# Stack copies in two halves of heads, later gathers, merged small matmuls, and expert tiles moved into the last sequence

## The diff under test

- The 24 stack copies of a sequence become 48, of 8 heads each, with two semaphores; q's and k's rows are ordered so that a half of the heads is a half of the partitions. Pass 1 waits for the first half before the first group of heads and for the second before the third group.
- In the bodies GpSimd starts the embedding gathers at step 24 instead of step 0, one sequence further ahead.
- The four transposes of a group's maxima become one, and the first block's four additions of the causal mask become one matmul over 512 columns.
- In the last body the output chain of the seventh sequence runs earlier (step numbers below), and its rows are routed at steps 28 to 31.
- The ring of tiles has 10 buffers, in the idle stack tiles of the other parity; the result is written over the tile in place; the loop over later tiles is unrolled.
- After the last body expert tiles begin between the first pieces of the eighth sequence's chain.

```diff
-    RT = 8
+    RT = 10
-        xin = vbuf[:, 0:RT * W].rearrange("p (u w) -> p u w", w=W)
+        spare = [pair[0].rearrange("p h s -> p (h s)").bitcast(F32) for pair in stacks]
+        xin = [spare[u % 2][:, u // 2 * W:(u // 2 + 1) * W] for u in range(RT)]
+        y = [row[:, D:2 * D] for row in xin]
...
-        def stack(engine, f, part, t):
+        def stack(engine, f, half, part, t, only=slice(None)):
...
-                        engine.dma_start(dst[r:TROWS:TROWS // PAIRS, :, :], parts[:, part, t, eo, :])\
+            heads = slice(half * HEADS // 2, (half + 1) * HEADS // 2)
+                engine.dma_start(dst[r:TROWS:TROWS // PAIRS, heads, :],
+                                 parts[half * P // 2:(half + 1) * P // 2, part, t, eo, :])\
+                    .then_inc(stacked[half].sem, 16)
...
-            sp.wait_ge(pv_done.sem, (B - 1) * pv_done.per)
-                if n == VN // W:
-                    sp.wait_ge(pv_done.sem, B * pv_done.per)
...
-                        if t == 0 and n.c < B:
-                            gather_start(n)
+                        if t == 24 and n.c + 1 < B:
+                            gather_start(n.plus(1))
...
             # GpSimd, after the last body
-                scatters(0, 8)
+                for n in range(14):
+                    scatter(n)
                 for i in range(T):
                     route(s, i)
-                scatters(8, NA)
+                for n in range(14, NT):
+                    scatter(n)
...
             # VectorE, in a body
-                        if t == 10:
-                            divide(b, G - 1, misc(5))
-                        if t in (20, 23):
-                            residual(s, t // 23)
+                        if t == (6 if last else 10):
+                            divide(b, G - 1, misc(4 if last else 5))
+                        if t in ((12, 14) if last else (20, 23)):
+                            residual(s, t // (14 if last else 23))
-                        if t == 37:
+                        if t == (24 if last else 37):
                             choose(s)
-                        if t == 39:
+                        if t == (26 if last else 39):
                             positions(s)
+                    if t == 30 and last:
+                        first_tiles()
...
             # TensorE
-                for i in range(T):
-                    mm = pe.transpose(view[:, i * P:(i + 1) * P],
-                                      mparts[:, g % 2, i, :, :].rearrange("p a h -> p (a h)"), idb[:, :])
+                pe.transpose(ps[0:MROWS * T * GROUP, bank, 0:P // 2].bitcast(BF16),
+                             mparts[:, g % 2, :, :, :].rearrange("p a h i -> p (a h i)"),
+                             idb[:, :]).then_inc(mt_ps.sem, 1)
...
-                if at == 0:
-                    pe.wait_ge(stacked.sem, stacked.at(s, stacked.per))
+                if k == 0 and g % 2 == 0:
+                    pe.wait_ge(stacked[g // 2].sem, stacked[g // 2].at(s, stacked[g // 2].per))
...
+                    if i == 0 and x_ == 0:
+                        pe.matmul(ps[:, bank, 0:n * P], idb[:, :], causal[:, :].unsqueeze(1).to_broadcast([P, n, P]),
+                                  start=True, stop=False)
...
             # TensorE, after the last body
+                turn_tile(0)
                 pv(s, G - 1, 2)
                 pv(s, G - 1, 3)
+                expert_tiles(0, 1)
                 turn_out(s, G - 1, misc(5))
+                expert_tiles(1, 3)
                 turn_rows(attn, misc(6), 0, aT_ps)
                 turn_rows(attn, misc(7), 1, aT_ps)
+                expert_tiles(3, 4)
                 for tile in range(T):
                     tokens_by(bT, wo, misc(10 + tile // 2), tile, wo_ps)
-                turn_tile((0, None), 0)
-                expert_tiles(0, 5)
+                expert_tiles(4, 10)
                 for c in range(C):
                     turn_rows(xn2, misc(16 + c), c, x2_ps)
-                expert_tiles(5, 6)
+                expert_tiles(10, 11)
                 gates(e)
-                expert_tiles(6, 8)
+                expert_tiles(11, 13)
                 ranks(e)
-                expert_tiles(8, NA)
+                expert_tiles(13, NA)
+                turn_tile(NA)
+                expert_tiles(NA, NT)
```

More of the change, by code:

```diff
@@ L210, in tower @@
         low = signal("low_parts", 2)
-        stacked = signal("stacked", 16 * 4 * len(TERMS))
+        stacked = [signal(f"stacked_half{x}", 16 * 4 * len(TERMS)) for x in range(2)]
         s1_ps = signal("scores_in_psum", A1)
@@ L288, in stack @@
             dst = (qs, ks)[t][f.parity]
[L289 to L292, removed]
-                        engine.dma_start(dst[r:TROWS:TROWS // PAIRS, :, :], parts[:, part, t, eo, :])\
[L294 to L305, removed]
+            heads = slice(half * HEADS // 2, (half + 1) * HEADS // 2)
+            rows = [(2 * n + eo, eo) for n, term in enumerate(TERMS) if term[t] == part for eo in range(2)]
+            for r, eo in rows[only]:
+                engine.dma_start(dst[r:TROWS:TROWS // PAIRS, heads, :],
+                                 parts[half * P // 2:(half + 1) * P // 2, part, t, eo, :])\
+                    .then_inc(stacked[half].sem, 16)
         def misc(m):
@@ L332, in start @@
                 sp.dma_start(wo[:], w_o).then_inc(consts2.sem, 16)
+                stack(sp, f, 0, 0, 0, slice(4, 6))
+                stack(sp, f, 0, 0, 1)
+                stack(sp, f, 0, 1, 0)
+                stack(sp, f, 0, 2, 1)
                 for part in range(3):
-                    stack(sp, f, part, 0)
+                    stack(sp, f, 1, part, 0)
                 max_rows(f, 0)
@@ L359, in body @@
                 if not last:
-                    stack(sp, f, 2, 0)
-                    stack(sp, f, 1, 1)
-                    stack(sp, f, 2, 1)
+                    stack(sp, f, 0, 2, 0)
+                    stack(sp, f, 0, 1, 1)
+                    stack(sp, f, 0, 2, 1)
+                    stack(sp, f, 1, 0, 0)
                 max_rows(s, 3)
                 if not last:
+                    for part, t in ((1, 0), (2, 0), (0, 1), (1, 1), (2, 1)):
+                        stack(sp, f, 1, part, t)
                     max_rows(f, 0)
@@ L368, in body, with load, end @@
                     sp.sem_inc(xr_free.sem, 1)
[L370 to L379, removed]
-            sp.wait_ge(pv_done.sem, (B - 1) * pv_done.per)
-            for n in range(NA):
-                if n == VN // W:
-                    sp.wait_ge(pv_done.sem, B * pv_done.per)
[L384 to L390, removed]
+            def load(n):
+                u = n % RT
+                row = sp.value_load(tiles[0:1, 0, n:n + 1], min_val=0, max_val=E * CAP)
+                if n >= RT:
+                    sp.wait_ge(y_out[u].sem, n // RT * 16)
+                sp.dma_start(xin[u], routed_rows[bass.ds(row, P), :]).then_inc(tile_in[u].sem, 16)
+            def end(s):
+                sp.wait_ge(ta_step.sem, N_TA)
+                for n in range(NA):
+                    load(n)
+                sp.wait_ge(routed.sem, B * routed.per)
+                sp.wait_ge(padded.sem, 16 * (E + 1))
+                sp.wait_ge(tb_step.sem, N_TB)
+                for n in range(NA, NT):
+                    load(n)
+                for u in range(RT):
+                    sp.wait_ge(y_out[u].sem, NT // RT * 16)
+            schedule(sp, start, body, end)
         @block.gpsimd
@@ L462, in start @@
                 f, n = s.plus(1), s.plus(2)
-                for m in (f, n):
+                for m in (f, n, n.plus(1)):
                     gather_start(m)
@@ L493, in body, with scatter @@
                             route(b, t - 41)
[L494 to L500, removed]
+                        if t == 43 and not last:
+                            route(b, 2)
+                            route(b, 3)
+                        if 28 <= t < 28 + T and last:
+                            route(b, t - 28)
+            def scatter(n):
+                u = n % RT
+                pool.wait_ge(y_rdy.sem, n + 1)
                 pool.sem_inc(waited.sem, 1)
                 nc.gpsimd.indirect_dma_start(
-                    out=out_rows, in_=y[:, u, :], in_offset=None,
-                    out_offset=bass.IndirectOffsetOnAxis(ap=xin[:, u, 2 * D:2 * D + 1].bitcast(U32), axis=0),
+                    out=out_rows, in_=y[u], in_offset=None,
+                    out_offset=bass.IndirectOffsetOnAxis(ap=xin[u][:, 2 * D:2 * D + 1].bitcast(U32), axis=0),
                     bounds_check=B * S - 1, oob_is_err=False).then_inc(y_out[u].sem, 16)
-            def scatters(a, b):
-                for n in range(a, b):
-                    scatter((n // RT, None), n % RT)
             def end(s):
-                scatters(0, 8)
+                for n in range(14):
+                    scatter(n)
                 for i in range(T):
                     route(s, i)
```

(78 more changed lines are left out.)

172 lines of the change are left out of this document (88 added, 84 removed).

## What the kernel has to compute

```python
h = one_hot(x) @ tok_weight                       # x: 8 sequences of 512 ids, rows of 256
# attention: 16 heads of 16, causal, rope on q and k
q, k, v = split(layernorm(h) @ W_qkv.T); q, k = rope(q), rope(k)
p = softmax(where(causal, q @ k.T / sqrt(16), -inf))
h = h + (p @ v) @ W_o.T
# one of 8 experts for each token
u = layernorm(h)
chosen = argmax(u @ gate_w.T)
out = h + u + expert_w[chosen] @ u
```

## The kernel as it stood

| what | before |
| --- | --- |
| time, median of 3 runs | 643.6 us (637.93 to 643.65) |
| the profiled execution: its own time, its span | 647.6 us, 645.5 us |
| TensorE matmuls busy | 542.6 us, 84% |
| VectorE, ScalarE, GpSimd busy | 442.8, 297.3, 328.9 us |
| mean granted TensorE clock | 0.933 of full speed |
| longest single wait of TensorE: pass 1 for the first stack copies | 20.0 us |
| TensorE's other waits for stack copies, three together | 1.0 us |
| TensorE's waits for the split maxima (10 times) | 17.4 us |

### One profiled run, no edit

How to read it: one execution, slowest core, us unless ns; L and a number is a source line. 1 busy time by engine, 2 the same in 40 slices (tenths; PEclk the granted TensorE clock), 3 DMA queues, 4 the chain that set the end, 5 groups by cost and what they waited for, 6 DMA issues and landing times.

```text
span 645.5 us, 12249 instructions
## 1 busy us (share of the span) xinstructions
PE 542.6 (84%) x3872; PEld 308.2 (48%) x3873; DVE 442.8 (69%) x1172; ACT 297.3 (46%) x553; POOL 328.9 (51%) x534
## 2 busy tenths in 40 slices
PE   0724879798998899899988998899989998886882
PEld 0312435344553555355545554455556453574661
DVE  3483878768987897689778967896778774454221
ACT  0020365447464654475555645564656555221220
POOL 4200484468347923882587258724752523337563
PEclk9975999799999998999998989898999998599997
DMA  4042332004101510141114011501240390277880
GB/s 126 8 134 61 140 121 79 1 10 138 62 22 56 162 37 35 57 152 34 67 49 157 4 67 48 159 3 68 67 132 2 100 118 3 85 238 232 249 249 19
DMA packets 45211, 57.32 MB, mean 89 GB/s; under 512 B 5713, under 2 KB 35952, under 8 KB 45016
## 3 DMA queue, kind: packets, MB, share of 16 engines
q1 hardware_dynamic: 37502, 40.94, 22.5%
q0 software_dynamic: 6016, 14.05, 5.9%
q10 hardware_dynamic: 1632, 1.57, 0.8%
HBM read 18.76 MB, written 16.07 MB: 54 GB/s over the span
## 4 chain that ended last, share of the span: by engine, by line
PE 50%; POOL 13%; issue 10%; DVE 9%; DMA 7%; ACT 3%; SPq 3%; ACTq 2%; POOLq 1%; DVEq 0%
PE ps L1103 10%; PE ps L1084 8%; PE ps L1067 7%; PE ps L1033 6%; POOL emb L412 3%; PE ps L1300 3%; DMA ks<-parts 3%; POOL routed_rows L456 3%; PE ps L1069 3%; SPq L293 3%; PE ps L1025 2%; PE ps L1050 2%; PE ps L1016 2%; DVE negm L730 2%; POOL probs L439 2%
## 5 line engine op out<-in xcount | busy, mean ns | idle before, releaser
L730 DVE TENSOR_REDUCE negm<-ps 128x1 f32<-128x384 f32 (+3 forms) x352 | 218.6, 636 | 85.6 <-PE ps L1069 84.2
L566 ACT ACTIVATE probs<-ps 128x512 f32<-128x512 f32 (+1 forms) x352 | 190.6, 556 | 150.2 <-PE ps L1084 127.8
L439 POOL TENSOR_SCALAR_AFFINE_SELECT probs<-probs 128x128 f32<-128x128 f32 (+2 forms) x352 | 120.8, 349 | 247.6 <-ACT probs L566 245.2
L1067 PE MATMUL ps<-ks,qs 96*128 96x384 bf16 (+3 forms) x512 | 142.1, 311 | 23.7 <-DMA ks<-parts 21.0
L1084 PE MATMUL ps<-qs,ks 99*128 99x256 bf16 (+3 forms) x512 | 130.7, 308 | 8.5 <-ACT probs L566 8.2
L1103 PE MATMUL ps<-probs,vbuf 128*32 128x512 f32 (+3 forms) x1024 | 103.7, 481 | 1.2 <-POOL probs L439 1.2
L1069 PE MATMUL ps<-causal,idb 128*128 128x128 bf16 x512 | 102.3, 225 | 0.0
L1084 PEld LDWEIGHTS ps<-qs,ks 99*128 99x128 bf16 x512 | 47.2, 100 | 79.0 <-issue 33.8
L1067 PEld LDWEIGHTS ps<-ks,qs 96*128 96x128 bf16 x512 | 50.7, 99 | 62.5 <-issue 36.0
L1025 PE MATMUL ps<-xnT,wqk 128*128 128x512 f32 x128 | 70.7, 646 | 2.7 <-DVE qk L723 2.0
L523 ACT ACTIVATE xnT<-ps 128x256 f32<-128x256 f32 (+1 forms) x56 | 24.9, 446 | 83.0 <-PE ps L1292 51.8
(11 more groups left out here) (95 smaller groups left out, 672.6 us busy)
## 6 DMA issues: line engine op xcount, KB each, us to landing
qs<-parts SPq DMA_DIRECT2D x96, 128.0 KB
ks<-parts SPq DMA_DIRECT2D x84, 128.0 KB
vbuf<-routed_rows SPq DMA_DIRECT2D x40, 258.0 KB, 3.5
routed_rows<-pad SPq DMA_DIRECT2D x9, 258.0 KB, 6.8
we<-in_w_exp SPq DMA_DIRECT2D x1, 2048.0 KB, 7.9
ks<-parts ACTq DMA_DIRECT2D x12, 128.0 KB
out<-probs,vbuf POOLq DMA_INDIRECT x40, 3.6
wqk<-in_w_qk SPq DMA_DIRECT2D x1, 512.0 KB, 3.7
```

The source lines that it names most:

```text
L439: nc.gpsimd.affine_select(out=v, in_=v, compare_op=ALU.is_ge, fill=zero, base=0, pattern=[[0, U2[k][2]], [1, P]], channel_multiplier=-1).t ...
L566: nc.scalar.activation(probs[:, n % RING, 0:w], ps[:, S2B + n % 2, 0:w], ACT.Exp, scale=HEAD_DIM ** -0.5).then_inc(exped.sem, 1)
L730: nc.vector.tensor_reduce(negm[:, g % 2, i, h0:h0 + n], ps[:, S1B + at % 3, 0:n * (i + 1) * P].rearrange("p (h w) -> p h w", h=n), AX.X, A ...
L1067: pe.matmul(ps[:, bank, x_ * w:(x_ + 1) * w], q[0:TROWS, hd, i * P:(i + 1) * P], kk[0:TROWS, hd, 0:w], start=True, stop=False)
```

## Measured

Change in run time: -3.5%.

The changed kernel takes 619.5 us (median of 4 runs, 616.68 to 624.48) where the kernel before takes 642.9 us in the same comparison: ratio 0.9648, 95% interval 0.9585 to 0.9711, so 3.5% faster. The profiled execution took 616.7 us, with a mean granted clock of 0.944 (0.933 before).

What follows compares the result with a forecast made beforehand. The prediction took three stages as bounds: the start (TensorE awaiting copies), the bodies (TensorE busy) and the tail (GpSimd's writes). 7 + 4 + 15 = 26 us from 643.6, with 2 given back, made 619 us, range 605 to 634.

Steps and rivals of the forecast that it cites:

- 7 us from the start: Start, TensorE's wait for the first stack copies: only 1.5 of 3 MB must land first, saving an estimated 7 us.
- 4 from the bodies: Bodies: one transpose for a group's four saves some 0.17 us, 5 us over 32 groups, counted as 4 us.
- 15 from the end: Tail, GpSimd's output writes: tile 0 ready near 556, last write ending near 621 instead of 635.5, 15 us saved.
- 2 for new waits in the last body: Last body: 2 us of the summed gain given back for new waits.
- the step that failed: Bodies: later gathers shorten the copies' chain, which outside the start held TensorE up for 1.0 us only, so nothing more gained.
- for the split maxima: Bodies: TensorE's 2.10 us wait in front of a group's four transposes was claimed to stay.
- one causal matmul of 512 columns costs what four of 128 did: Bodies: neighbouring matmuls of 128 columns start 0.06 us apart, so merging the causal ones saves nothing.
- the 20 later writes follow at once behind the early ones: Tail: after 14 writes near 582, four routes (5 us), 6 writes (8 us), 20 later ones (26 us), ending near 621.
- The strongest other side: Issuing of copies: at 1.39 us per half, seven bodies grow 5 us each, about 660 us; slower by over 1%: 0.08.

## Review

### Why the time came out as predicted, and its parts did not

The prediction was 619 us and the kernel takes 619.5: the time was right, but by luck: two of its terms were wrong and cancelled. It summed 7 us from the start, 4 from the bodies and 15 from the end, less 2 for new waits in the last body. In the two traces the start gives 8.9, the first seven bodies 20.3, and the last body with the end only 1.3.

**The main cause** of the measured 23.4 us is the later start of GpSimd's embedding gathers, the largest single part. With the gathers alone put back into the changed kernel it takes 631.7 instead of 619.5 us, and its first seven bodies 436.5 instead of 417.5; with the gathers alone moved in the kernel before, that takes 632.9 instead of 641.7, and its bodies 424.6 instead of 437.8. Before, four gathers at steps 1 to 4 of a body held up GpSimd's rope sums; ScalarE, which took the split and the next exp in its program's order, stood up to 3.07 us in front of the split that needs these sums; and TensorE waited 1.4 to 2.0 us for that exp in bodies 3 to 6, with a granted clock of 0.95 or 0.97 there. With the late gathers these waits are gone. They are not the whole loss: body 2 of the kernel before, at the full clock and with a wait of 0.36 us for the exp, took 60.85 us, and with the gathers alone moved a body at the full clock takes 59.52.

**Bodies, the step that failed.** "Later gathers shorten the copies' chain, which outside the start held TensorE up for 1.0 us only: nothing more." The price of that chain was right, but the gathers also stood in another: rope sum, split, exp. TensorE's wait for the exp, 8.2 us in total, stood in the same list of waits, and was not followed back to its origin. Nor was its largest wait in the bodies, for the split maxima, which the prediction let stand at 2.10 us: it fell to 1.66 us with the gathers alone moved and rose to 2.11 with them alone put back. It ends with a subtraction on GpSimd, beside which one of VectorE's small operations takes 1.57 or 2.07 us instead of some 0.2; the changed kernel still loses 15.6 us to this wait. With the gathers early again, ScalarE's first split of q three steps later (its second two) and GpSimd's subtractions later too, TensorE waited 23.2 us for the exp instead of 9.4 and 3.1 us for the split maxima instead of 16.7, and the kernel took 642.6 us. So the waits can be moved about, but how the early gathers' cost divides among them is not shown. The merges, which I priced at 4 us, are worth that at the full clock (59.52 against 58.97 us a body with the four small ones put back), but the run with them put back took 616.8 us: no gain in time is measured. That one causal matmul of 512 columns costs what four of 128 did is right: 0.22 us now, and four starts 0.06 us apart before. The Trainium skill, page "TensorE: Matmul & The Clock Gate", section "Wait — 56ns, not 53.3ns?", gives matmuls in a row a spacing that grows with their columns; the trace agrees (0.06 us for 128 columns, 0.22 for 512).

**Start, 7 us predicted, 8.9 measured, but by another way.** I took the 7 us from the last transfer, which lasted 7.30 us. It became only 3.3 us shorter, and it began 5.6 us earlier, to which I had given nothing: with the halves came a new order of the issues, in which ScalarE issues its first copies at 32.4 us, after one split, instead of 38.4, after four. Together the copies land at 48.4 instead of 57.3 us. With whole copies and the old order put back the last transfer took 4.51 us, only 0.5 more than with halves, but began 4.9 us later; the start is 6.6 us longer and the kernel takes 627.9 us. So most of this gain is the earlier issuing; what the halves bring without the new order no run shows.

**End, 15 us predicted, 8.7 there, and the last body gives 7.4 back.** The first write of a tile did come 13 us earlier, counted from the last sequence's copy of outputs (3.1 us after it instead of 16.0). But the prediction let the 20 later writes follow at once behind the early ones. They did not: the 21st write waited 4.29 us, because its tile needs the eighth sequence's positions, its routed rows and a load. With the early tiles out of the way, that chain bounds the end; the later writes begin 46.9 us after the mark, where I had 41 (52.4 before). And the 2 us for new waits were too few. The seventh sequence's norm, squeezed into fewer steps, lets TensorE run dry in the last body. Windows of the changed kernel there:

```profile
501.00:502.00 1.00, 0.00 (x0) 0.00 (x0) 1.00 (x4) 0.00 (x0) 0.00 (x0) 0.71 1.29 157
502.00:503.00 1.00, 0.05 (x1) 0.06 (x1) 1.00 (x4) 0.00 (x0) 0.00 (x0) 0.50 1.15 140
503.00:504.00 1.00, 1.00 (x5) 0.94 (x6) 0.36 (x1) 0.00 (x0) 0.00 (x0) 0.50 1.23 159
```

TensorE waits 2.75 us for the normed rows, VectorE is busy all that time, and the clock stands at 0.5 afterwards; the stretch has a mean of 0.78 (0.90 before). Part of the 7.4 us is this clock: the same last body took 50.0 to 51.1 us at 0.87 to 0.90 in the runs with the early gathers, the small matmuls or the whole copies put back, and 53.2 here. With the old last body and end put back the kernel takes 622.9 us, so this whole part is worth some 3 us at most; the ranges of the two (617.8 to 625.9 and 616.7 to 624.5) overlap.

**The strongest other side** (660 us if issuing a half costs 1.39 us, as a whole copy did at the start) did not come. In the bodies the issue of a copy takes 0.65 us whether it carries 128 or 64 KB (six in 3.89 us in either trace, rows below), so 48 take 31 us of a body of 59. The condition held, a half costs as much as a whole, but its price in the bodies was less than half of the one that I took from the start, where ScalarE's issues took 0.62 to 1.45 us each. Before, then after:

```profile
216.16 3.89 SPq L293 DMA_DIRECT2D ks<-parts  x6
...
200.51 3.89 SPq L286 DMA_DIRECT2D ks<-parts  x6
```

The parts were timed in two sets of runs apart from the changed kernel's own; the kernel before had medians of 642.9, 646.3 and 641.7 us in the three. By the ratios to it the gathers put back cost 7.5 us instead of 12.2 and the whole copies some 4 instead of 8.4, so the sizes are good to some 4 us. The order does not hang on this: in one set, with the gathers back the kernel took 631.7 us, with whole copies 627.9, with the old last body and end 622.9, with the four small matmuls 616.8.

### What to carry to other kernels

Follow each recurring wait of the bounding engine back, through what the other engines were doing in their program order, to an instruction that could stand elsewhere; a short wait behind an engine that is half idle can hide the largest item, and moving work that nobody needs yet (here the gathers) is the cheap remedy. Moving the waiting instruction instead may only move the wait: with ScalarE's split three steps later TensorE's wait for the exp rose from 9.4 to 23.2 us. When the work behind a chain is pulled forward, price the end by the chain and the work separately: the longer of the two remains.

### What the runs showed of the hardware that was not expected

- In the kernel before, TensorE's idle stretch in the 406 to 408 window is followed by rows at the 1.2 GHz level (0.62, 0.50), back at 1.00 in the 412 row; so a wait of 2.1 us can cost more than itself. It does not each time: bodies of the changed kernel with the same wait of 1.66 us took 58.97 us at a clock of 1.00 and 60.58 at 0.97.
- One of VectorE's operations on 16 elements per partition, some 0.2 us long elsewhere, took 0.78 to 2.07 us in each of bodies 2 to 7 and ended within 0.05 us of GpSimd's subtraction of 1,024 elements per partition (2.13 us). Where the subtraction was moved by two steps none took longer than 0.37 us.
- Taking out 192 of 3,872 matmuls gave no measurable time.
- Issuing a copy of 64 KB took as long as one of 128 KB, 0.65 us each in the bodies.
